# Embedding the first two image pairs chunk by chunk in a vision-block kernel

**Profiler page.** How to read it: one execution, slowest core, us unless ns; L and a number is a source line. 1 busy time by engine, 2 the same in 40 slices (tenths; PEclk the granted TensorE clock), 3 DMA queues, 4 the chain that set the end, 5 groups by cost and what they waited for, 6 DMA issues and landing times.

```text
span 116.6 us, 2149 instructions; the slowest of 8 cores (114.3 to 116.6 us)
## 1 busy us (share of the span) xinstructions
PE 108.8 (93%) x670; PEld 102.5 (88%) x670; DVE 93.3 (80%) x271; ACT 67.3 (58%) x161; POOL 44.2 (38%) x50
## 2 busy tenths in 40 slices
PE   6965999999999999999999999999999979999980
PEld 6624979999999999999999999999999868999970
DVE  0127759989988978889854996999989998997961
ACT  5113326163596235886861169899617898997310
POOL 6220303915596945311000030349330776537000
PEclk9999599999999999999999999999999999999999
DMA  2989989991001001011000000000000002201114
GB/s 51 235 229 312 306 276 319 285 335 40 0 1 53 0 26 36 3 51 40 13 6 0 0 3 0 6 0 0 0 0 0 0 0 86 97 34 69 69 69 138
DMA packets 5578, 9.29 MB, mean 80 GB/s; under 512 B 568, under 2 KB 3904, under 8 KB 5568
## 3 DMA queue, kind: packets, MB, share of 16 engines
q1 hardware_dynamic: 5568, 9.17, 25.2%
HBM read 7.55 MB, written 1.61 MB: 79 GB/s over the span
## 4 chain that ended last, share of the span: by engine, by line
PE 76%; DMA 7%; DVE 6%; POOL 4%; issue 3%; SPq 1%; DVEq 0%
PE bank L839 18%; PE bank L841 16%; PE bank L840 16%; PE bank L978 8%; PE bank L957 7%; DMA first<-in_first 7%; PE bank L863 6%; PE bank L967 2%; POOL kkL L283 2%; PE bank L999 1%; DVE statY L679 1%; PE bank L895 1%; POOL gate L503 1%; POOL rstd_shift L572 1%; SPq L549 1%
## 5 line engine op out<-in xcount | busy, mean ns | idle before, releaser
L572 POOL TENSOR_TENSOR rstd_shift<-var_epsY,minus_half 98x4 f32<-98x4 f32 x4 | 4.3, 1073 | 25.8 <-DVE var_epsY L702 25.8
L978 PE MATMUL bank<-PT,ht 98*128 98x196 f32 (+1 forms) x64 | 10.0, 301 | 0.0
L957 PE MATMUL bank<-hT,q 128*98 128x98 f32 (+1 forms) x64 | 9.9, 296 | 0.0
L978 PEld LDWEIGHTS bank<-PT,ht 98*128 98x128 f32 x64 | 9.6, 191 | 0.0
L607 ACT ACTIVATE P<-P,neg_max 98x98 f32<-98x98 f32 (+1 forms) x16 | 6.5, 411 | 4.9 <-DVE neg_max L743 4.8
L839 PE MATMUL bank<-pat1H,WpH 128*128 128x392 f32 x16 | 6.2, 388 | 2.3 <-DVE WpL L283 1.6
L957 PEld LDWEIGHTS bank<-hT,q 128*98 128x98 f32 x64 | 8.1, 166 | 0.2
L462 ACT ACTIVATE x2t<-bank,rstd_shift 98x256 f32<-98x256 f32 x16 | 8.0, 583 | 0.0
L397 ACT ACTIVATE hT<-bank,first 128x392 f32<-128x392 f32 x5 | 2.9, 585 | 8.5 <-PE bank L841 5.1
L567 POOL TENSOR_TENSOR rstd<-var_epsX,minus_half 98x4 f32<-98x4 f32 x4 | 4.0, 1012 | 8.2 <-DVE var_epsX L702 8.2
L283 POOL TENSOR_TENSOR hL<-hT,hH 128x392 fp32r<-128x392 f32 x4 | 5.6, 1397 | 3.8 <-ACT hH L277 3.8
(11 more groups left out here) (177 smaller groups left out, 383.0 us busy)
## 6 DMA issues: line engine op xcount, KB each, us to landing
first<-in_first SPq DMA_DIRECT2D x6, 328.0 KB, 7.0
pix<-in_x SPq DMA_DIRECT2D x5, 392.0 KB, 8.4
out<-gate SPq DMA_DIRECT2D x7, 196.0 KB, 1.9
first<-in_x SPq DMA_DIRECT2D x3, 392.0 KB, 7.2
row_x<-stored_line_x SPq DMA_DIRECT2D x4, 150.1 KB
pix<-in_x SPq DMA_DIRECT2D x2, 196.0 KB, 9.1
qk<-in_attn_qk SPq DMA_DIRECT2D x1, 256.0 KB, 11.1
ov<-in_attn_ov SPq DMA_DIRECT2D x1, 256.0 KB, 11.2
```

Source lines behind the costliest of these rows:

```text
L572: pool.tensor_tensor(inverse, var_eps["Y"][a][:], minus_half[:], ALU.pow).then_inc(rstd_y.sem(a), 1)
L957: pe.matmul(bank("S", a, i)[0:TT, query_block(h)], q[a % Q_RING][:, c, qs], hT[a][:, c, ks], start=c == 0, stop=False)
L978: mm = pe.matmul(bank("Z", a, m)[:, i * T + k * TT:(i + 1) * T], ht[a % HT_RING][:, 2 * i + k, e], PT[a % 2][:, i, key_block(k)], start=k ...
```

**Starting point.**

| what | value |
|---|---|
| median of 3 runs | 118.01 us (117.0 to 118.83) |
| span of the profiled execution, slowest core (core 7) | 116.6 us |
| spans of the 8 cores | 114.3 to 116.6 us |
| TensorE busy | 108.8 us, 93% |
| VectorE busy | 93.3 us, 80% |
| ScalarE busy | 67.3 us, 58% |
| GpSimd busy | 44.2 us, 38% |
| HBM read, written | 7.55 MB, 1.61 MB |

**Computes.**

```python
# tokens: 16x16 patches of a 224x224 image, 196 tokens of 768 values, D = 256
y = einsum('npd,ed->npe', patches, W) + b + pos          # embedding
h = y
scores = einsum('bsd,de,bte->bst', ln(h), qk, ln(h)) / 16   # causal mask, softmax
h = h + einsum('bst,btd,de->bse', attn, ln(h), ov)
xr, xk = mu * ln(h) + (1 - mu) * previous_token(ln(h))   # one mu for each
h = h + sigmoid(xr @ Wr.T) * (square(relu(xk @ Wk.T)) @ Wv.T)
```

**Modification.** The first chunk of the second pair is loaded right behind the first chunk of the first, and both pairs go through the embedding together, one chunk of weights after the other. Eleven of these twelve patch chunks are done in halves, all but chunk 0 of the first pair. The parts of the first pair's chunks are kept in tiles that the feed-forward part uses later (`head_split`). The scores of an image get their mask by one matmul over both query blocks instead of one for each. The lists of all engines, the bank of each product and the engine of each copy are chosen anew. Helpers that no call used are gone.

```diff
--- before.py
+++ after.py
 WARM_BANK = 0
-TURNED_X, TURNED_Y = (), ()
 WEIGHTS_SPLIT = {0: (0, 1, 2, 3), 2: (0, 1, 2, 3), 3: (0, 1, 2, 3), 4: (0, 1, 2, 3)}
-CARRIED_X = (0, 1, 2, 3)
-FIRST_SPLIT = (2, 3, 4)
+FIRST_SPLIT = (1, 2, 3, 4, 5, 6, 7, 8, 9, 10, 11)
...
+        head_split = [xr_s, xk_s, kk_s, *pat]
...
         def first_high_part(eng, n):
             eng.wait_ge(first_came[n], 16)
-            if n >= PC:
-                for m in range(DC):
-                    eng.wait_ge(*embedded[m].done(0, 0))
-            copy(eng, pat[n // 2 % PG][0][:, n % 2, :], pix[n // 2][:, n % 2, :]).then_inc(first_high.sem(0, n), 1)
+            copy(eng, head_split[n // 2][0][:, n % 2, :], pix[n // 2][:, n % 2, :]).then_inc(first_high.sem(0, n), 1)
 
         def first_low_part(eng, n):
             eng.wait_ge(*first_high.done(0, n))
-            subtract(eng, pat[n // 2 % PG][1][:, n % 2, :], pix[n // 2][:, n % 2, :], pat[n // 2 % PG][0][:, n % 2, :]
+            subtract(eng, head_split[n // 2][1][:, n % 2, :], pix[n // 2][:, n % 2, :], head_split[n // 2][0][:, n % 2, :]
                      ).then_inc(first_low.sem(0, n), 1)
...
+            def chunk_of_first(n):
+                sp.dma_start(first[:, n, :], head[n]).then_inc(first_came[n], 16)
+
             def chunk_of_second(n):
-                sp.dma_start(pix[n // 2][:, n % 2, :], x[0, 0, :, n % 2, :]).then_inc(first_came[n], 16)
+                sp.dma_start(pix[n // 2][:, n % 2, :], x[0, n // 2 - PG, :, n % 2, :]).then_inc(first_came[n], 16)
 
             def patches(a, g):
-                if PG * a + g >= RING:
-                    b, f = divmod(PG * a + g - RING, PG)
-                    if b == 0:
+                if a == 2:
+                    for m in range(DC):
+                        sp.wait_ge(*embedded[0][m].done(0, g))
+                else:
+                    split_ones = [n for n in (PC + 2 * g, PC + 2 * g + 1) if n in FIRST_SPLIT]
+                    wait(sp, *first_low.parts(0, *split_ones))
+                    if len(split_ones) < 2:
                         for m in range(DC):
-                            sp.wait_ge(*embedded[m].done(0, f))
-                    elif (b, f) == (1, 0):
-                        wait(sp, *first_low.parts(0, PC, PC + 1))
-                    else:
-                        sp.wait_ge(*pat_low.done(b - 1, f))
+                            sp.wait_ge(*embedded[1][m].done(0, g))
                 sp.dma_start(pix[ring(a, g)][:], x[a - 1, g]).then_inc(pix_came(a, g)[0], 16)
 
             def weight(n):
                 if n >= 2:
                     for m in range(DC):
-                        sp.wait_ge(*embedded[m].done(0, n - 2))
+                        sp.wait_ge(*embedded[0][m].done(0, n - 2))
+                        if not {PC + 2 * (n - 2), PC + 2 * (n - 2) + 1} <= set(FIRST_SPLIT):
+                            sp.wait_ge(*embedded[1][m].done(0, n - 2))
...
-            for n in range(PC):
-                sp.dma_start(first[:, n, :], head[n]).then_inc(first_came[n], 16)
-            chunk_of_second(6); chunk_of_second(7); patches(1, 1); patches(1, 2); weight(0); weight(1); patches(2, 0)
-            patches(2, 1); weight(2); weight(3); patches(2, 2); weight(4); patches(3, 0); patches(3, 1); patches(3, 2)
-            line_of_x(0); row_of_x(0); line_of_x(1); row_of_x(1); line_of_x(2); row_of_x(2); line_of_x(3); row_of_x(3)
-            store(0, 0); store(0, 1); store(1, 0); store(1, 1); store(2, 0); store(2, 1); store(3, 0); store_last(0)
-            store_last(1)
+            chunk_of_first(0); chunk_of_second(6); chunk_of_second(7); chunk_of_first(1); chunk_of_second(8); chunk_of_first(2)
+            chunk_of_first(3); chunk_of_second(9); chunk_of_first(4); chunk_of_first(5); patches(2, 0); chunk_of_second(10)
+            weight(0); patches(2, 1); chunk_of_second(11); patches(3, 0); patches(2, 2); patches(3, 2); weight(3); weight(1)
+            weight(2); patches(3, 1); weight(4); line_of_x(0); row_of_x(0); line_of_x(1); row_of_x(1); line_of_x(2); row_of_x(2)
+            line_of_x(3); row_of_x(3); store(0, 0); store(0, 1); store(1, 1); store(1, 0); store(2, 0); store(2, 1); store_last(0)
...
-            pool.tensor_copy(mask_bf[:], mask[:]).then_inc(mask_made, 1)
+            for h in range(2):
+                pool.tensor_copy(mask_bf[:, h, :], mask[:]).then_inc(mask_made, 1)
...
             def embed_first(n, m, *free):
                 wait(pe, *free)
-                pe.wait_ge(first_came[n], 16)
+                a, k = divmod(n, PC)
+                e = slice(m * 128, (m + 1) * 128)
+                pe.wait_ge(first_came[k], 16)
                 if n in FIRST_SPLIT:
-                    pe.wait_ge(*wp_low.done(0, n))
+                    pe.wait_ge(*wp_low.done(0, k))
                     pe.wait_ge(*first_low.done(0, n))
-                    e = slice(m * 128, (m + 1) * 128)
-                    mm = three_pass(bank("E", 0, m)[:, 0:PAIR], (WpH[:, n, e], WpL[:, n, e]),
-                                    [part[:, n % 2, :] for part in pat[n // 2]], n == 0, n == PC - 1)
-                    if n % 2:
-                        mm.then_inc(embedded[m].sem(0), 1)
-                    return
-                mm = pe.matmul(bank("E", 0, m)[:, 0:PAIR], Wp_w[:, n, m * 128:(m + 1) * 128], pix[n // 2][:, n % 2, :],
-                               start=n == 0, stop=n == PC - 1)
+                    mm = three_pass(bank("E", a, m)[:, 0:PAIR], (WpH[:, k, e], WpL[:, k, e]),
+                                    [part[:, n % 2, :] for part in head_split[n // 2]], k == 0, k == PC - 1)
+                else:
+                    pe.wait_ge(first_came[n], 16)
+                    mm = pe.matmul(bank("E", a, m)[:, 0:PAIR], Wp_w[:, k, e], pix[n // 2][:, n % 2, :],
+                                   start=k == 0, stop=k == PC - 1)
                 if n % 2:
-                    mm.then_inc(embedded[m].sem(0), 1)
-
-            def embed_chunk(n, m, *free):
-                wait(pe, *free)
-                pe.wait_ge(*wp_low.done(0, n - PC))
-                pe.wait_ge(*first_low.done(0, n))
-                e = slice(m * 128, (m + 1) * 128)
-                mm = three_pass(bank("E", 1, m)[:, 0:PAIR], (WpH[:, n - PC, e], WpL[:, n - PC, e]),
-                                [part[:, n % 2, :] for part in pat[0]], n == PC, False)
-                if n == PC + 1:
-                    mm.then_inc(embedded[m].sem(1), 1)
+                    mm.then_inc(embedded[a][m].sem(0), 1)
 
             def embed(a, g, m, *free):
                 wait(pe, *free)
-                if a == 1:
+                if a == 2:
                     wait(pe, *wp_low.parts(0, 2 * g, 2 * g + 1))
-                pe.wait_ge(*pat_low.done(a - 1, g))
+                pe.wait_ge(*pat_low.done(a - 2, g))
                 e = slice(m * 128, (m + 1) * 128)
                 for n in (2 * g, 2 * g + 1):
                     mm = three_pass(bank("E", a, m)[:, 0:PAIR], (WpH[:, n, e], WpL[:, n, e]),
                                     [part[:, n % 2, :] for part in pat[g]], n == 0, n == PC - 1)
-                mm.then_inc(embedded[m].sem(a), 1)
+                mm.then_inc(embedded[a][m].sem(0), 1)
...
             def scores(a, i, *free):
                 wait(pe, *free)
-                pe.wait_ge(mask_made, 2)
+                pe.wait_ge(mask_made, 3)
                 wait(pe, *q_done.parts(a, 0, 1))
+                o = bank("S", a, i)[0:TT, 0:2 * T]
                 for h in range(2):
                     qs = slice(i * T + h * TT, i * T + (h + 1) * TT)
                     ks = slice(i * T, i * T + (h + 1) * TT)
                     for c in range(DC):
-                        pe.matmul(bank("S", a, i)[0:TT, query_block(h)], q[a % Q_RING][:, c, qs], hT[a][:, c, ks], start=c == 0,
-                                  stop=False)
-                    mm = pe.matmul(bank("S", a, i)[0:TT, 2 * h * TT:(2 * h + 1) * TT], ident_bf[:], mask_bf[:], start=False, stop=True)
-                mm.then_inc(scored.sem(a), 1)
+                        pe.matmul(bank("S", a, i)[0:TT, query_block(h)], q[a % Q_RING][:, c, qs], hT[a][:, c, ks],
+                                  start=h == 0 and c == 0, stop=False)
+                pe.matmul(by_image(o)[:, :, 0:TT], ident_bf[:], mask_bf[:], start=False, stop=True).then_inc(scored.sem(a), 1)
...
-            embed_first(0, 0); embed_first(0, 1); embed_first(1, 0); embed_first(1, 1); embed_first(2, 0); embed_first(2, 1)
-            embed_first(3, 0); embed_first(3, 1); embed_first(4, 0); embed_first(4, 1); embed_first(5, 0); embed_first(5, 1)
-            embed_chunk(6, 0); embed_chunk(6, 1); turn_h(0, 0); embed_chunk(7, 0); embed_chunk(7, 1); turn_h(0, 1)
-            embed(1, 1, 0); embed(1, 1, 1); mean_columns(0); mean_columns(1); embed(1, 2, 1); embed(1, 2, 0); embed(2, 0, 1)
-            embed(2, 0, 0, ht_done.done(0, 0)); embed(2, 1, 0); embed(2, 2, 0); turn_h(1, 0); turn_h(1, 1); line_of_x(0)
```

(87 more changed lines are left out.)

182 lines of the change are left out of this document (80 added, 102 removed), and 30 rows, old and new, of the table BANKS.

**After the run.** New time over old: 1.030, so slower.

The changed kernel takes 121.65 us in the median, the kernel before 117.97 us beside it: slower, with a ratio of 1.030 (95% interval 1.022 to 1.038). The profiled execution took 121.78 us with a span of 119.5 us on its longest core. Spans leave 2.2 to 2.4 us of an execution out. In some executions of every kernel a part of the cores shows a lower TensorE clock and the time is longer; ratios leave these out, and where they would shift a kernel's median by much only its ratio is given.

What follows compares the result with a forecast made beforehand. TensorE was taken to set the time; 118.0 less 0.4 (head), 0.5 (matmuls), 0.1 (mask), 0.2 (tail) and 0.2 (half clock) gave 116.6 us, range 114.3 to 118.7 us.

Steps and rivals of the forecast that it cites:

- TensorE would never lack work after about 11.6 us: End of the head: TensorE has work without pause from about 11.6 us either way, so the head gains only 0.4 us.
- a credit of 0.2 us for the tail: From 86 to 112 us: only 0.9 us of TensorE idle time is to be had, 0.2 us taken as gain.
- stalls between attention stages: Way to the other side: later pair 0 hidden state and more waits stall TensorE, about 120.8 us; slower given 0.14.
- the gain of 0.4 us: Head: each landed weight chunk feeds four products instead of two, against later first-pair chunks and two more splits; 0.4 us gained.
- 2.3 us of idle time at the start: Before the unbroken stretch: TensorE busy 4.42 of 6.71 us, 2.3 us idle, 1.6 of them ahead of the first split group.
- Three fast matmuls for one in full precision: Chunks 1 and 5 of the first pair, four products: 0.12 us saved each, 0.5 us in all.
- the mask under 0.1 us: Scores: one mask matmul streams the same 196 columns in one instruction instead of two, saving under 0.1 us.
- the half clock: The shown core ran 3.08 us at half clock, losing 1.5 us; 0.2 us counted as gain.
- the forecast's 0.6 us: TensorE work removed: 0.5 us from the first pair's split matmuls and 0.1 us from the mask matmul.

Runs made afterwards that it cites:

- a first form: Changed kernel's head and load queue, but behind the head the lists, banks and engine choices of the kernel before; 132.04 us, ratio 1.123.
- a second: New head before the old lists, with edited load queue, products of chunks 10 and 11 and some VectorE and ScalarE work earlier; 122.22 us, ratio 1.031.

**Why the prediction was wrong.**

The forecast was 116.6 us, 1.2% faster; the kernel took 121.65 us, 3.0% slower. **The main cause is the trip of the softmax row through memory, which the new lists leave uncovered.** With that trip taken away from the changed kernel (its scores scaled by other numbers, same sizes) the ratio to the kernel before fell from 1.030 to 1.009, and TensorE's idle time between 40 and 75 us fell from 1.65 us on the mean of the cores to 0.00 on every core. With one 4-value operation of VectorE moved as well it was 0.999 (0.994 to 1.004): the loss is gone with these two causes.

**The step that failed: that TensorE would never lack work after about 11.6 us.** It was read off the kernel before, where TensorE is busy without a pause from 14.44 to 86 us. But that is a property of its lists, and the change replaces every list. The prediction priced the matmuls, the head and the gaps known from before, gave the new lists a credit of 0.2 us for the tail and named stalls between attention stages only as the way it could go wrong (120.8 us). That was the way it went: on the mean of the cores TensorE's idle time grew by 1.2 us between 12 and 25 us, by 1.65 us between 40 and 75 us and by 0.7 us behind 75 us, where the credit had been given.

**How the row makes TensorE wait.** Each maximum of the scores needs a row that goes through a 1.5 KB store and a broadcast load. The new lists bring the first pair's softmax forward, from 46.7 to 38 us, but not its row: the row's load is issued at 37.83 us, 3 us later than before. The chain of waits of the changed kernel around the third pair's row, core 7 (start, length, what):

```profile
53.72 0.25 ACT line_x L273
...
53.99 1.12 DMA stored_line_x<-line_x
...
55.13 4.00 DMA row_x<-stored_line_x
...
59.58 0.60 DVE ovL L279
```

The trip costs 5.4 us from the copy to the landing. The row load of pair 0, and VectorE's rows at the first maximum of pair 0 and of pair 2, in the changed kernel:

```profile
37.83 0.32 SPq L528 DMA_DIRECT2D row_x<-stored_line_x  x1
...
41.78 0.32 DVE L726 CUSTOM_DVE_ANT_0 P<-bank,row_x,rstd 98x98 f32<-98x98 f32 x1 [3.81 <-PE bank L926]
...
59.25 0.32 DVE L726 CUSTOM_DVE_ANT_0 P<-bank,row_x,rstd 98x98 f32<-98x98 f32 x1 [1.97 <-DMA row_x<-stored_line_x]
```

The row load and the first maximum of pair 0 in the kernel before:

```profile
34.85 0.32 SPq L537 DMA_DIRECT2D row_x<-stored_line_x  x1
...
46.68 0.30 DVE L736 CUSTOM_DVE_ANT_0 P<-bank,row_x,rstd 98x98 f32<-98x98 f32 x1
```

Before, the row had been asked for 11.8 us ahead and nothing was waited for. After, VectorE of core 7 stands still for 3.8 and 2.0 us with its list behind it. The releaser named for the first wait, TensorE, had been done since 36.3 us; the row load, issued at 37.83 us, would land at 41.8 us if it took the 4.00 us of pair 2's (an estimate). In the run without the trip this maximum ran at 37.5 us on core 1, right behind the operation ahead of it. What stands behind the maxima then comes late for TensorE. At 60.28 us TensorE had been idle for 1.35 us before the first output projection, because the low half of its weight (`ovL` above) stood right behind the maximum of pair 2. The cores differ in how much of this they meet, between 40 and 75 us from 0.5 us of idle time on core 1 to 3.2 us on core 7, and the slowest core sets the time.

The Trainium skill, "DMA: Bandwidth & Descriptors", section "Rules for kernel authors", advises to issue a DMA early, compute, and wait on its semaphore late. By that rule the kernel before had the row right and the new lists have it wrong; the trace agrees, with a distance of 11.8 us from issue to use before and of 3.95 us after.

**The second part of the loss: a 4-value operation that took 2 us.** VectorE's shift of pair 2, 0.15 us elsewhere, started at 88.08 us and ended with two subtractions that GpSimd ran from 88.01 to 90.05 us. The additions for pair 3 stood behind it and TensorE idled 1.52 to 1.56 us on each of the eight cores. With the shift moved behind the additions the stall was 0.7 us and the idle time behind 75 us fell from 1.59 to 0.75 us on the mean of the cores. The ratio went from 1.030 to 1.021, with intervals that overlap. Without the trip of the row, the same edit took the ratio from 1.009 (1.004 to 1.014) to 0.999 (0.994 to 1.004). The Trainium skill, "GPSIMD Engine Reference", section "Specifications", says that GpSimd shares its SBUF interfaces with VectorE and that they contend where a VectorE instruction has two SBUF inputs. The trace agrees: the shift has two such inputs and was held, the additions, with one input in a bank, took their usual 0.57 us beside GpSimd.

**The head: the gain of 0.4 us was not there.** The forecast counted on 2.3 us of idle time at the start, which was core 7's, the longest of the eight. TensorE idles 1.58 us between 4.65 and 12 us on the mean of the cores, as before (1.52), with loads at 246 to 265 GB/s against 252 to 267. Then a new wait comes: seven of the eight cores wait 1.03 to 1.72 us for chunk 11. The loads of this stretch stand in SyncE's queue behind buffers that come free later than before, the first at 11.7 us instead of 7.9. The DMA rate between 12 and 25 us, 300 to 308 GB/s on the cores before, is 202 to 242 now. On the mean of the cores TensorE idles 1.2 us more in this stretch. But the load is only a part of this wait. On core 0:

```profile
20.87 0.53 ACT L273 ACTIVATE pat2H<-pix 128x392 fp32r<-128x392 f32 x1 [1.18 <-DMA pix<-in_x]
21.00 1.88 POOL L279 TENSOR_TENSOR pat1L<-first,pat1H 128x784 fp32r<-128x784 f32 x1 [2.16 <-DVE pat1H L273]
21.44 1.86 DVE L279 TENSOR_TENSOR pat2L<-pix,pat2H 128x392 fp32r<-128x392 f32 x1 [0.52 <-ACT pat2H L273]
...
23.44 0.42 PE L826 MATMUL bank<-pat2H,WpH 128*128 128x392 f32 x1 [1.42 <-DVE pat2L L279]
```

The chunk has landed by 20.87 us, and its subtraction on VectorE, 0.57 us for chunk 10, takes 1.86 us: it ends 0.4 us after a subtraction of GpSimd that ran from 21.00 to 22.88 us. On cores 0, 1, 2 and 4 it takes 1.86 to 1.93 us, which is 1.3 us more than for chunk 10, against waits of 1.26 to 1.71 us. No run varied this. With the queue reordered so that chunk 11 came in time, the idle time in this stretch was 1.8 us, and the ratio 1.042 (1.032 to 1.051). These waits are no larger cause than that: they are still there (1.27 us) in the run whose ratio was 0.999, where the smaller matmul work stands against them.

**The mask was priced too low.** Three fast matmuls for one in full precision were to save 0.5 us, and the mask under 0.1 us. The scores of one image take 1.10 us from start to start in the changed kernel (41.03 to 42.13 us) and took 1.16 before (64.96 to 66.12 us), so the mask saves some 0.06 us in each of eight, 0.5 us and not 0.1. Core 7's TensorE was busy for 2.1 us less, of which 1.5 us is the half clock that it had before and not after, and that would leave the forecast's 0.6 us. But on the other seven cores, none with that half clock, the busy time fell by 1.2 us on the mean. So the sum undervalued the saving, and a larger saving was outweighed all the same. With the mask matmul alone in the kernel before, TensorE was busy for 0.8 us less on the mean of the eight cores, and the ratio was 0.997 (0.988 to 1.006), which leaves either size open.

**What stays open.** How much the head would be worth with lists made for it. Behind the new head the lists of before had no gap between 40 and 75 us, but 11.3 us of waits between 12 and 40 us in a first form and 3.2 us in a second (ratio 1.031, 1.016 to 1.047). They say that the gaps behind 40 us belong to the new lists, and nothing on what the head costs at best. Nor is it settled why five operations moved ahead of the first maximum left 2.1 us idle between 40 and 75 us: one of them took 3.2 us beside GpSimd, which was seen and not varied. The time of the changed kernel without the hold of chunk 11's subtraction is open too.

**What to carry to other kernels.**

When a change rewrites the order of every engine, a bottleneck that never pauses in the trace of before is no promise: look first for the longest round trips that the old order covers (here a store and a broadcast load, 5.1 us together) and ask whether the new order still asks for them early enough. What such a wait costs is read at the bottleneck, in what was queued behind the waiting operation: here VectorE of core 7 stood for 5.8 us, and TensorE idled 3.2 us between 40 and 75 us. Removed matmul time in a head that hangs on loads and splits can come back as a wait a few microseconds later: here 1.35 us less work stood against 1.2 us of new idle time between 12 and 25 us.

**What the hardware showed that was not expected.**

An operation of VectorE with two inputs in SBUF can be held through two instructions of GpSimd that follow each other: 1.99 us for 4 values a row beside two subtractions, and 3.20 us for a subtraction of two larger tiles, 0.68 us elsewhere, beside two instructions of GpSimd, from 38.05 to 41.60 us. It isn't always so: on core 7 of the changed kernel a subtraction of VectorE started at 54.51 us and took 1.33 us, which is 0.4 us past the end of GpSimd's first instruction (55.43 us), and GpSimd's second took 1.34 us, until 56.72 us. A load of one 1.5 KB row broadcast to 98 partitions took 4.00 us from issue to landing, and the store ahead of it 1.12 us. The Trainium skill, "DMA: Bandwidth & Descriptors", section "Anatomy of one DMA — SWDGE (gpsimd) path", puts the fixed cost of one DMA on GpSimd's path at about 2.0 us. These came from SyncE's queue, and one lies below that figure and one above it.
